# A kernel for one AdaLN block with attention and experts: the first sequence's reciprocals spread over three engines, and the second sequence's norm and keys moved in the order of the work

**Profiler page.** How to read it: one execution, slowest core, us unless ns; L and a number is a source line. 1 busy time by engine, 2 the same in 40 slices (tenths; PEclk the granted TensorE clock), 3 DMA queues, 4 the chain that set the end, 5 groups by cost and what they waited for, 6 DMA issues and landing times.

```text
span 287.4 us, 3816 instructions
## 1 busy us (share of the span) xinstructions
PE 269.3 (94%) x1204; PEld 217.8 (76%) x1204; DVE 198.1 (69%) x333; ACT 144.9 (50%) x234; POOL 140.7 (49%) x106
## 2 busy tenths in 40 slices
PE   3989999789996999999999999999999999999994
PEld 2866787658784787887887888878888888888883
DVE  2989949884989988999568668454555445544542
ACT  4675548326522669743644567445444543455420
POOL 1395969594523444856362543453454345534500
PEclk9979779979999799999999999999999999999999
DMA  6960002010264534354444252265455544555101
GB/s 213 389 261 0 2 14 97 3 40 15 59 168 144 176 126 149 123 173 162 159 153 157 91 178 82 95 227 193 125 170 182 164 140 152 183 177 165 44 0 73
DMA packets 18352, 37.52 MB, mean 131 GB/s; under 512 B 2944, under 2 KB 4736, under 8 KB 18208
## 3 DMA queue, kind: packets, MB, share of 16 engines
q1 hardware_dynamic: 17424, 35.95, 38.4%
q10 hardware_dynamic: 912, 1.38, 1.4%
HBM read 36.20 MB, written 1.11 MB: 130 GB/s over the span
## 4 chain that ended last, share of the span: by engine, by line
PE 73%; DVE 11%; POOL 4%; ACT 4%; DMA 3%; issue 2%; SPq 0%; DVEq 0%; ACTq 0%; POOLq 0%
PE bank L440 24%; PE bank L441 23%; PE bank L449 23%; DVE xtok L958 2%; DMA xtok<-in_x 1%; POOL wl L305 1%; PE bank L529 1%; DMA cwide<-crows 1%; DVE xT L1190 1%; POOL rstd L295 1%; DVE bank L1173 1%; DVE stats L901 1%; DVE stats L952 1%; POOL hl L362 1%; ACT wh L692 1%
## 5 line engine op out<-in xcount | busy, mean ns | idle before, releaser
L305 POOL TENSOR_TENSOR wl<-stage,wh 128x768 fp32r<-128x768 f32 x50 | 95.7, 1913 | 109.4 <-ACT wh L692 109.4
L440 PE MATMUL bank<-hh,wh 128*128 128x512 f32 x200 | 80.2, 401 | 3.2 <-POOL wl L305 2.7
L441 PE MATMUL bank<-hh,wl 128*128 128x512 f32 x200 | 79.2, 396 | 0.0
L805 ACT ACTIVATE act_h<-bank 128x512 fp32r<-128x512 f32 x50 | 29.9, 598 | 82.8 <-DVE bank L1173 76.7
L449 PE MATMUL bank<-hl,wh 128*128 128x512 f32 x196 | 61.1, 393 | 0.0
L1168 DVE TENSOR_TENSOR bank<-bank,cwide 128x512 f32<-128x512 f32 x44 | 30.6, 696 | 32.8 <-PE bank L449 31.9
L1180 DVE TENSOR_TENSOR act_l<-bank,act_h 128x512 fp32r<-128x512 f32 x50 | 34.2, 683 | 24.2 <-ACT act_h L805 24.0
L440 PEld LDWEIGHTS bank<-hh,wh 128*128 128x128 f32 x200 | 38.4, 192 | 12.5 <-POOL wl L305 3.1
L441 PEld LDWEIGHTS bank<-hh,wl 128*128 128x128 f32 x200 | 38.3, 191 | 7.7
L449 PEld LDWEIGHTS bank<-hl,wh 128*128 128x128 f32 x196 | 37.2, 190 | 8.0
L692 ACT ACTIVATE wh<-stage 128x768 fp32r<-128x768 f32 x50 | 42.1, 842 | 0.0
(11 more groups left out here) (152 smaller groups left out, 299.6 us busy)
## 6 DMA issues: line engine op xcount, KB each, us to landing
stage<-in_tiles SPq DMA_DIRECT2D x50, 384.0 KB, 3.2
cwide<-crows SPq DMA_DIRECT2D x40, 128.0 KB, 3.3
cwide<-crows SPq DMA_DIRECT2D x8, 224.0 KB, 3.2
cwide<-crows SPq DMA_DIRECT2D x8, 192.0 KB, 3.5
qkv<-in_aw SPq DMA_DIRECT2D x5, 256.0 KB, 5.9
cwide<-crows SPq DMA_DIRECT2D x8, 160.0 KB, 3.4
xT<-in_xT SPq DMA_DIRECT2D x1, 1024.0 KB, 10.4
outT<-xT ACTq DMA_DIRECT2D x4, 256.0 KB, 2.9
```

Source lines behind the costliest of these rows:

```text
L305: pool.tensor_tensor(wl[:, r % RING, :], stage[:, r % STAGE, 0:WCOLS], wh[:, r % RING, 0:WCOLS], ALU.subtract).then_inc(wl_ready, 1)
L440: pe.matmul(out, wts_h[k], x_h[k], start=first and k == 0, stop=False)
L441: pe.matmul(out, wts_l[k], x_h[k], start=False, stop=False)
L805: act.activation(act_h[:, r % 3, :], u_ps[r % len(u_ps)][:], ACT.Copy).then_inc(acth_ready, 1)
```

**Timings so far.**

| what | value |
|---|---|
| time, median of 3 | 290.18 us (287.91 to 291.46) |
| the profiled execution | 289.16 us |
| its span | 287.4 us |
| TensorE matmul busy | 269.3 us (94%) |
| VectorE busy | 198.1 us (69%) |
| ScalarE busy | 144.9 us (50%) |
| GpSimd busy | 140.7 us (49%) |
| mean granted clock of TensorE | 0.97 |
| chain that ended last | PE 73%, DVE 11%, POOL 4%, ACT 4% |

**Task.**

```python
qw = jnp.exp(lin(query, Wqa, bqa) * scale)
qw = qw / jnp.cumsum(qw, axis=1)
pooled_query = jnp.cumsum(qw * query, axis=1)
mixed_keys = pooled_query * keys
kw = jnp.exp(lin(mixed_keys, Wka, bka) * scale)
kw = kw / jnp.cumsum(kw, axis=1)
pooled_keys = jnp.cumsum(kw * mixed_keys, axis=1)
return pooled_keys * values
```

**Modification.** The four reciprocals of the first sequence (two halves of queries, two of mixed keys) are replaced. VectorE's scan writes the running sum in PSUM. ScalarE reads its bits as an integer, negates them and adds a constant, which gives a first guess of the reciprocal (`guess`). VectorE multiplies guess and sum (`test`). The guess is then refined by two quadratic factors in that product: ScalarE makes each quadratic as a Square with scale and bias (`squares`), and VectorE adds a constant and multiplies (`scale_weighed`, two operations). GpSimd weighs the guess with the product of query or key in the meantime, ahead of the two factors. The second weighing of the keys is no longer cut in two.

In HEAD the second sequence's keys go behind the first sequence's ka0, ka1 and v1, and its qa0 and qa1 go behind x0 and x1. The modulation product goes behind k1 and into bank 1. ScalarE normalizes three of the second sequence's four tiles, and casts the first tile of weights, behind the squares of the queries; GpSimd's low parts of z, q and of two weight tiles move too. Two waits are put in for banks that are reused.

```diff
@@ -40,6 +40,10 @@
+FLIP = 2.0 ** 31
+LEAD_TERM = 0.0007243295904538804
+QUADRATICS = ((2.93667777, 4.03499107), (7.68832223, 2.49376163))
+ROOT = LEAD_TERM ** 0.25
...
@@ -64,8 +68,9 @@
-HEAD += [(1, n) for n in ("z0", "z1", "k0", "k1")] + [(0, n) for n in ("v0", "ka0", "ka1", "v1")]
-HEAD += [(1, n) for n in ("q0", "q1", "v0", "v1", "qa0", "qa1")] + [(0, n) for n in ("x0", "x1", "n0", "n1", "router")]
+HEAD += [(1, "z0"), (1, "z1")] + [(0, n) for n in ("v0", "ka0", "ka1", "v1")]
+HEAD += [(1, n) for n in ("k0", "k1", "q0", "q1", "v0", "v1")]
+HEAD += [(0, n) for n in ("x0", "x1")] + [(1, "qa0"), (1, "qa1")] + [(0, n) for n in ("n0", "n1", "router")]
...
@@ -76,7 +81,7 @@
-FIRST = TAKEN.index((1, "q0"))
+FIRST = TAKEN.index((1, "k0"))
...
@@ -218,6 +226,10 @@
+        def sum_ps(m):
+            return bank[HEAD_BANK[0, "qa"] + m]
...
@@ -281,6 +293,8 @@
+            for n, (real, _) in enumerate(QUADRATICS):
+                mark(pool.memset(quad_bias[:, n:n + 1], -ROOT * real))
...
@@ -350,11 +364,11 @@
-            def weigh(nth, x, m, c=slice(0, S)):
+            def weigh(nth, x, m):
                 pool.wait_ge((qprod, kprod)[x], m + 1)
-                pool.wait_ge(inverted, nth)
-                pool.tensor_tensor(run[:, m, c], run[:, m, c], qkv[0][:, x, m, c], ALU.mult).then_inc(weighed, 1)
+                pool.wait_ge(tested, nth)
+                pool.tensor_tensor(run[:, m, :], run[:, m, :], qkv[0][:, x, m, :], ALU.mult).then_inc(weighed, 1)
...
@@ -380,28 +394,27 @@
-            weigh(1, 0, 0)
+            for m in range(KD):
+                weigh(m + 1, 0, m)
+            mix_first_keys()
+            weight_low(0, 0)
+            split_mixed()
             for k in range(KD):
                 split_z(k)
-            weigh(2, 0, 1)
-            mix_first_keys()
-            split_mixed()
-            weight_low(0, 0)
             for m in range(KD):
                 key_product(0, m)
-            weight_low(1, 1)
-            weigh(3, 1, 0)
-            for m in range(KD):
-                split_q(1, m)
-            for c in HALF:
-                weigh(4, 1, 1, c)
+            for m in range(KD):
+                weigh(KD + m + 1, 1, m)
             pool.wait_ge(pooled, 3)
             pool.wait_ge(group_out, OUT[0, "v0"])
             pool.wait_ge(xT_in, 16)
             for c in HALF:
                 mix_first_values(c)
+            for m in range(KD):
+                split_q(1, m)
             inverse_std(2, 1, slice(0, NT // 2))
             inverse_std(2, 2, slice(NT // 2, NT))
+            weight_low(1, 1)
...
@@ -498,11 +511,11 @@
-                        (0, "v0"): (mod_taken, 3), (0, "v1"): (group_out, OUT[0, "q1"]),
+                        (0, "v0"): (scaled_once, KD), (0, "v1"): (mod_taken, 3),
                         (1, "q0"): (group_out, OUT[1, "k0"]), (1, "q1"): (group_out, OUT[1, "k1"]),
                         (1, "v0"): (group_out, OUT[1, "q0"]), (1, "v1"): (group_out, OUT[1, "q1"]),
                         (1, "qa0"): (group_out, OUT[1, "v0"]), (1, "qa1"): (group_out, OUT[1, "v1"]),
-                        (0, "x0"): (mk_full, 1)}
+                        (0, "x0"): (scaled_once, 2 * KD)}
...
@@ -618,9 +631,9 @@
-                if g == (1, "z1"):
-                    pe.wait_ge(group_out, OUT[0, "q0"])
-                    modulation(["sb", "cb", "gb"], wmod_in, bank[0])
+                if g == (0, "k1"):
+                    pe.wait_ge(group_out, OUT[0, "q1"])
+                    modulation(["sb", "cb", "gb"], wmod_in, bank[1])
...
@@ -776,16 +789,33 @@
-                if (b, m) == (0, 1):
-                    act.wait_ge(mk_split[m], 1)
-                    act.activation(qkv[0][:, 1, m, :], src, ACT.Copy).then_inc(mk_full, 1)
+            def mixed_full():
+                act.wait_ge(mk_split[1], 1)
+                act.activation(qkv[0][:, 1, 1, :], bank[HEAD_BANK[0, "k"] + 1][:], ACT.Copy).then_inc(mk_full, 1)
+            def guess(nth, m):
+                act.wait_ge(summed, nth)
+                act.activation(run[:, m, :].bitcast(mybir.dt.int32), sum_ps(m)[:].bitcast(mybir.dt.int32), ACT.Copy,
+                               scale=-1.0, bias=FLIP).then_inc(guessed, 1)
+            def squares(nth, m, to):
+                act.wait_ge(tested, nth)
+                if nth == KD:
+                    act.wait_ge(scaled_once, 1)
+                for n, out in enumerate((to, sum_ps(m))):
+                    ins = act.activation(out[:], sum_ps(m)[:], ACT.Square, scale=ROOT, bias=quad_bias[:, n:n + 1])
+                ins.then_inc(squared, 1)
             def take_modulation():
                 act.wait_ge(mod_done, 2)
                 for i, name in enumerate(("sb", "cb", "gb")):
                     act.activation(modT[:, MOD_T[name]].rearrange("p k b -> p (k b)"),
-                                   bank[0][:, i * KD * B:(i + 1) * KD * B], ACT.Copy,
+                                   bank[1][:, i * KD * B:(i + 1) * KD * B], ACT.Copy,
...
@@ -826,25 +856,35 @@
-            normalize(1, range(NT))
             out_of(0, "qa1")
+            guess(1, 0)
+            normalize(1, range(0, 1))
+            guess(2, 1)
+            squares(1, 0, bank[0])
             out_of(0, "k0")
-            for k in range(KD):
-                out_of(1, f"z{k}")
+            squares(2, 1, bank[0])
             weight_high(0, 0)
+            normalize(1, range(1, NT))
             take_modulation()
-            for k in range(KD):
-                out_of(1, f"k{k}")
-            for m in range(KD):
-                mixed_high(0, m)
+            mixed_high(0, 0)
+            out_of(1, "z0")
+            mixed_high(0, 1)
+            out_of(1, "z1")
             for g in TAKEN[TAKEN.index((0, "ka0")):TAKEN.index((0, "cT"))]:
+                if g == (0, "ka1"):
+                    mixed_full()
                 if g == (1, "qa0"):
-                    act.wait_ge(inverted, 2 * KD)
+                    act.wait_ge(weighed, 2 * KD)
                 if g == (0, "n0"):
                     act.wait_ge(mod_taken, 2)
                     weight_high(2, 2)
                 out_of(*g)
                 if g == (0, "ka1"):
+                    for m in range(KD):
+                        guess(KD + m + 1, m)
+                    for m in range(KD):
+                        squares(KD + m + 1, m, bank[2 + m])
+                if g == (1, "v1"):
...
@@ -1027,26 +1067,40 @@
-            def sum_and_invert(m, weights):
-                idle = group_bank(0, f"{weights}{m}")
+            def sum_up(m, weights):
                 dve.wait_ge(group_out, OUT[0, f"{weights}{m}"])
-                total = mark(dve.tensor_tensor_scan(run[:, m, :], ew[:, m, :], idle[:], 0.0, ALU.add, ALU.bypass))
-                settle(total)
-                dve.reciprocal(run[:, m, :], run[:, m, :]).then_inc(inverted, 1)
-            def pool_weighed(nth, m, weights, x, c=slice(0, S)):
-                idle = group_bank(0, f"{weights}{m}")
+                dve.tensor_tensor_scan(sum_ps(m)[:], ew[:, m, :], sum_ps(m)[:], 0.0,
+                                       ALU.add, ALU.bypass).then_inc(summed, 1)
+            def test(nth, m):
+                dve.wait_ge(summed, nth)
+                dve.wait_ge(guessed, nth)
+                dve.tensor_tensor(sum_ps(m)[:], run[:, m, :], sum_ps(m)[:], ALU.mult).then_inc(tested, 1)
+            def scale_weighed(nth, m, squares):
+                dve.wait_ge(squared, nth)
+                dve.wait_ge(weighed, nth)
+                dve.scalar_tensor_tensor(out=run[:, m, :], in0=squares[:], scalar=(ROOT * QUADRATICS[0][1]) ** 2,
+                                         in1=run[:, m, :], op0=ALU.add, op1=ALU.mult).then_inc(scaled_once, 1)
+                dve.wait_ge(scaled_once, nth)
+                dve.scalar_tensor_tensor(out=run[:, m, :], in0=sum_ps(m)[:], scalar=(ROOT * QUADRATICS[1][1]) ** 2,
+                                         in1=run[:, m, :], op0=ALU.add, op1=ALU.mult).then_inc(inverted, 1)
+            def pool_weighed(nth, inv, m, x, c=slice(0, S)):
                 before = qkv[0][:, x, m, c.start - 1:c.start] if c.start else 0.0
-                dve.wait_ge(weighed, nth)
+                dve.wait_ge(inverted, inv)
                 if c.start:
                     dve.wait_ge(pooled, nth - 1)
-                dve.tensor_tensor_scan(qkv[0][:, x, m, c], run[:, m, c], idle[:, c], before,
+                dve.tensor_tensor_scan(qkv[0][:, x, m, c], run[:, m, c], sum_ps(m)[:, c], before,
                                        ALU.add, ALU.bypass).then_inc(pooled, 1)
             def mix_with_keys(m):
+                dve.wait_ge(group_done, NTH[0, f"k{m}"])
...
@@ -1230,17 +1284,24 @@
-                sum_and_invert(m, "qa")
-            for m in range(KD):
-                pool_weighed(m + 1, m, "qa", 0)
+                sum_up(m, "qa")
+            for m in range(KD):
+                test(m + 1, m)
+            for m in range(KD):
```

(15 more changed lines are left out.)

**Outcome.** New time over old: 1.0148, so slower.

The changed kernel takes 293.63 us (median of 4, 293.12 to 297.42), the kernel before 290.5 us in the same comparison: ratio 1.0148, 95% interval 1.0100 to 1.0196. By the medians it is slower by 3.1 us.

What follows compares the result with a forecast made beforehand. Until x1 a chain through all engines was taken to bound the kernel, behind it nearly gapless TensorE. Terms +2.2 - 1.2 and an even chance of some 2 us more gave about +2 us: 292.0 us, range 287.0 to 296.5.

Steps and rivals of the forecast that it cites:

- VectorE saves about 1 us for each half, ScalarE gets 8 us more: First sequence's four halves: products replace 3.35 us reciprocals, VectorE gains about 1 us each; ScalarE's activations add 8 us.
- The mixed keys about 1 us earlier: First pooling: the second half of mixed keys, at 36.8 us before, should come about 1 us earlier.
- The keys' weights 0.8 us earlier: First pooling: the keys' weights, at 41.2 us before, should come about 0.8 us earlier.
- The low clock was foreseen for v0 and ka0: Around 36 to 42 us before: the second sequence's transposes, v0 and ka0 would run at the low clock (0.71).
- TensorE's idle time near 31 to 34 us: Second sequence's norm: normalized behind squares that wait for VectorE, so TensorE stands idle near 31 to 34 us.
- The mixed values at 52.5 us, 1.9 us earlier: Second pooling: the mixed values, ended at 54.4 us before, would be ready at about 52.5 us.
- ScalarE's guesses and squares ahead of the takings delay the products on xT by 2.2 us: Second pooling: ScalarE empties banks late, so the products on xT start at about 54.5 us, 2.2 us later.
- A drop of the clock at that wait, up to 1 us for each of four groups: The gap before q0 may drop the clock, costing up to 1 us for each of four groups.
- qa0 and qa1 keep the clock up and give back 1.2 us: Behind x1: qa0 and qa1 fill the wait, keeping the clock up for six slow products; about 1.2 us back.
- 2.2 - 1.2 + 1: The forecast's sum: products on xT 2.2 us later, 1.2 us given back, an even chance of some 2 us more.
- the even chance of 2 us more: Term of the sum: an even chance of some 2 us more, beside the possible clock drop before q0.
- its other side: Strongest opposite case: ScalarE does not hold up TensorE, 1.9 us and 1.2 us are both kept; time 287.2 us.

**Why the prediction was right in direction and range, and what it missed.**

The forecast was 292.0 us, 2 us slower; measured were 293.63 us, 3.1 us slower.

**Main cause.** In the changed kernel TensorE stands idle 5.2 us between the first sum of the attention's weights and the products on xT, against 0.5 us before. Only 2.9 us of that is paid for by the two groups (qa0, qa1) that now come later, and the rest, with some 0.6 us that fit a lower clock, makes the products on xT start 2.4 us later. Both waits end with ScalarE: 2.2 us for the normalized tiles and 2.9 us for k0 and k1 to leave their banks, each behind squares of the new reciprocal. With the normalizing and the two takings moved ahead in ScalarE's list, and nothing else changed, the kernel took 290.62 us, 0.9994 (0.9955 to 1.0034) of the kernel before. By place in the traces the normalizing is worth 0.9 us of that (keys' weights 13.2 us behind the first sum, not 14.1) and the takings 2.5 us (from these weights to the products on xT 13.1 us, not 15.6; some 1.2 us of it is q0, no longer made at the low clock). Under this lies the order of the groups: with k0 and k1 put behind the keys' attention alone, reciprocals as before, TensorE waited 3.2 us for the mixed keys and the kernel took 1.0105 (1.0060 to 1.0151) of the time before. With the whole new order and VectorE's reciprocals put back it took 1.0100 (1.0045 to 1.0154). With qa0 and qa1 moved alone it took 0.9958 (0.9901 to 1.0015).

**VectorE saves about 1 us for each half, ScalarE gets 8 us more: held.** The test, a product, took 0.67 to 0.70 us and each of the two scalings 0.67 to 0.69 us, in place of a reciprocal of 3.35 us; VectorE's busy time fell by 4.7 us (198.1 to 193.4) and ScalarE's busy time rose by 7.1 us (144.9 to 152.0).

**The mixed keys about 1 us earlier: held**, 1.3 us. **The keys' weights 0.8 us earlier: too little**, 2.1 us. The low clock was foreseen for v0 and ka0; the trace shows it for the transposes and the first part of v0, and ka0 at full speed (matmuls of 0.39 us). TensorE's idle time near 31 to 34 us was foreseen too and came (2.2 us up to 34.5 us); the sum has no term for it, and moving the normalizing ahead brought the keys' weights 0.9 us forward.

**The mixed values at 52.5 us, 1.9 us earlier: mis-sized**, and without effect. They came 3.4 us earlier, and VectorE then waited 6.6 us for x.

**ScalarE's guesses and squares ahead of the takings delay the products on xT by 2.2 us: held**, 2.4 us. The squares ended at 46.5 us (forecast about 47), and TensorE waited 2.9 us.

**A drop of the clock at that wait, up to 1 us for each of four groups: one group only.** q0 was made at the low level (0.63 us for a matmul), about 1.2 us more for its six matmuls; q1 was but for its first matmul at full speed, and v0 and v1 were so throughout.

**qa0 and qa1 keep the clock up and give back 1.2 us: the step that failed.** The clock was kept up: the first tile's matmuls took 0.39 us, where they took 0.63 us before. But nothing came back. From the norm's first take-out to the router's logits the kernel before needs 6.7 us (59.77 to 66.46) and the changed one 6.85 us (63.62 to 70.47), because it now ends with VectorE's low parts. They are done 5.0 us behind the take-out in the kernel before, where TensorE, busy for 6.2 of the 6.7 us, just does not wait for them, and 5.2 us behind it in the changed one, where TensorE is early. VectorE in the kernel before, then in the changed one:

```profile
60.69 0.81 DVE L964 TENSOR_SCALAR hf<-bank,modT 128x512 f32<-128x512 f32 x1 [1.33 <-ACT hh L735]
61.53 3.27 DVE L923 TENSOR_TENSOR hl<-hf,hh 128x512 fp32r<-128x512 f32 x2
```

```profile
64.53 0.81 DVE L1004 TENSOR_SCALAR hf<-bank,modT 128x512 f32<-128x512 f32 x1 [1.70 <-ACT hh L748]
65.37 3.48 DVE L963 TENSOR_TENSOR hl<-hf,hh 128x512 fp32r<-128x512 f32 x2
```

And TensorE's wait for them in the changed kernel:

```profile
68.91 0.50 PE L659 MATMUL bank<-hl,wh 128*128 128x512 f32 x1 [0.86 <-DVE hl L963]
```

The sum thus reads: 2.4 us at the products on xT, 0.4 us from there to the norm (7.5 us before, 7.9 us now: qa0, qa1 and the cast of a weight tile stand between), 0.16 us to the logits, and nothing afterwards: 2.9 us, where the forecast had 2.2 - 1.2 + 1. The 1.2 us were not given back, and of the even chance of 2 us more little came beyond the 2.4 us; that these two misses nearly cancel is luck. The forecast's sum also gives 292.2 us, not 292.0, when added to 290.18 us, and its other side 287.1 us, not 287.2.

**What stays open.** Taking k0 and k1 out early alone gave 1.0172 of the time before, and normalizing first alone 1.0119, though the products on xT came 1.1 and 0.7 us earlier. In both traces the clock fell at the first tile, so that the stretch to the router's logits took 7.7 and 7.6 us. In the changed kernel and with both edits TensorE had the same matmuls and the same wait there (0.85 to 0.86 us) and the clock did not fall. Why was not tested. The moment of a fall also moved where the code is the same: ahead of the keys' weights it came 5.0 us behind the first sum in the changed kernel and 8.1 us behind it with the early takings, where v0 and ka0 then ran at the low level and the keys' weights came 1.5 us later. So a single trace does not say what an edit does to the clock, and what each edit is worth alone in the kernel's time is not shown.

**What to carry to other kernels.**

When work is moved to an engine that is half idle, look at what stands behind it in that engine's list: a taking out of a bank, or a normalized tile, that the bottleneck waits for pays for every operation put ahead of it. When a group of matmuls is moved, ask first which wait it filled. And a clock that is kept up is worth its price only where TensorE's matmuls end the stretch; see which wait comes last there before counting it.

**What the runs showed of the hardware.**

The start of the kernel varies, with the same code: the first sum began between 24.8 and 28.5 us in the eight profiled kernels. The late ones needed about twice the time for some of their first matmuls: the 24 one-column matmuls of the biases took 2.73 us in the kernel before and 5.12 us where the first sum came at 28.5 us, and eight matmuls of 256 columns 1.97 us in the kernel before and 3.71 us in the changed one:

```profile
9.49 1.97 PE L462 MATMUL bank<-wmod,cs_wide 128*128 128x256 f32 x8
```

```profile
10.44 3.71 PE L475 MATMUL bank<-wmod,cs_wide 128*128 128x256 f32 x8
```

That looks like the lower of the clock's two levels (1.2 and 2.4 GHz), but the rows of these stretches give a granted clock of 1.00, so the clock as the cause is not shown. Differences of 1 to 3 us can't be read from spans alone; they are counted here from the first sum.

TensorE's granted clock can fall while the trace has it busy. In the changed kernel it went from 1.00 to 0.50, the lower level, at 31.0 us, within the 24 matmuls of two columns (28.86 to 31.98 us); the wait of 2.2 us began only at 32.3 us, so it did not bring that fall. The second fall, at 48.1 us, came within the wait of 2.9 us.

```profile
28.86:31.00 2.14, 2.14 (x21) 2.14 (x20) 0.83 (x2) 2.01 (x4) 2.14 (x2) 1.00 0.00 0
31.00:32.29 1.29, 1.29 (x7) 1.00 (x6) 1.08 (x2) 0.33 (x1) 1.29 (x2) 0.52 0.00 0
```

```profile
31.00:36.00 5.00, 2.76 (x12) 1.88 (x12) 4.69 (x6) 4.04 (x10) 3.37 (x4) 0.50 0.00 0
```

The Trainium skill, page "TensorE: Matmul & The Clock Gate", section "Terms", puts the price of low-clock time at that time multiplied by one minus the ratio, here a half. By the mean clocks of the stretch up to the products on xT, the changed kernel spent 10.1 us of it at the low level (2 x 0.17 x 29.67) and the one with both edits 3.2 us (2 x 0.06 x 26.30), so an estimate by that page is 3.5 us less; PE's busy time fell by 2.1 us. The traces agree with it as an upper bound: a part of the low-clock time was idle, as the 2.2 us ahead of 34.5 us in the changed kernel.
